# Second product of a graph layer: degrees in blocks of 4 and 8 row tiles, items from row tile 7, parts of 4, 8 and 12 row tiles

## The chip, the cores and the metric

The kernel runs on one core of one Trainium2 chip. The metric is the device time of one execution in microseconds (us). Engines are called PE (matrix products; PEld is its weight load), DVE, ACT and POOL (elementwise work), and SP (which only issues DMAs here).

## The reference, cut to what matters

`x` is 8192 x 128, `adj` (called A) is 8192 x 8192, all in float32.

```python
def _lap_mul(A, x):
    d = 1.0 / jnp.sqrt(jnp.sum(A, axis=-1))
    return d[:, None] * (A @ (d[:, None] * x))

h = jnp.maximum(_layernorm(x), 0.0)
z = leaky_relu(_lap_mul(A, h) @ W1 + b1, 0.1)
sq = jnp.sum(z * z, axis=-1)
d2 = jnp.maximum(sq[:, None] + sq[None, :] - 2.0 * (z @ z.T), 0.0)
S = jnp.exp(-jnp.sqrt(d2 + 1e-10) / 2.0)
S = where(S is among the 4 largest of its row, S, 0.0)
out = x + _lap_mul(S + A, h) @ W2 + b2
```

## The kernel before, in words

There are 64 row tiles of 128 rows, and 16 column groups of 512 columns. A is read from HBM in tiles of 512 x 512 (1 MB), laid out so that a tile is 128 partitions by 2048.

**First pass** (to about 740 us): for each of 16 row blocks the 16 tiles of A are added up by DVE (`add_tile`, L953; the sums of the rows) and, where the scaled rows of h are there already, multiplied by PE (`first_tile`, L1186). Most tiles go through a ring of 8 slots that SP fills. Some tiles are kept for a later product: POOL loads those (`load_kept`, L376) into slots of their own, once PE has used what lay there. In the same stretch of POOL's program stand, for each of 8 groups of rows, `low_rows_of` (L775: the low part of h's rows, x - high(x)), which waits for a product of PE or a copy of ACT, and the store of h to DRAM (L788), which waits for ACT.

**Second stretch** (to about 1080 us): the other tiles of the first product, in split precision (high and low parts), and z.

**Search** (1080 to about 2306 us): for each row tile t, PE makes the 8192 similarities in 8 pairs p = 0 to 7 of 1024 columns each (`similar_to`, L1310 to L1312, six products; at an even pair also the four small products of `norms`, L1302). ACT copies each pair out of PSUM into `v` (`copy_v`, L646). DVE then finds the 8 largest of the row (MAX8, L1077) and their places (FIND_INDEX8, L1083). `v` has room for two row tiles, so the copies of tile t wait for the search of tile t-2.

The second product, (S + A) @ (d h), needs the new degrees d. They are made in blocks of 8 row tiles. When t is a multiple of 8, DVE makes the distances (L1089, L1092) after row tile t-1; POOL keeps the places (L850, at pair 4 of tile t, behind DVE's search of tile t-1); ACT makes the similarities and a root at pairs 2 and 6 of tile t+1 (L685 to L692); DVE makes degrees (L1098 to L1100) and refines the root (L919 to L922). From the tenth row tile after the block's first, "posts" (`scale_stage`, L672; POOL L856) scale 4 row tiles of h each and store them to `hs_dram`; "splits" load them again and make a high and a low part (`hsH`, L681; `hsL`, L864). Both use the one buffer `stage`, which POOL loads when the step before is done with it.

The first 24 row tiles of the second product are made inside the search, as **items**: an item is one row tile of A^T for one column group of 512. There are 384. SP loads an item (256 KB, L471) into a slot of `ringS` once the high and the low part of the item 4 before are made; ACT makes its high part (`high`, L664), POOL its low part (`low`, L840), both 3 items ahead (LEAD), and PE multiplies (`multiply`, L1291 to L1293) behind a pair of the search. Items begin at row tile 12 (FIRST) and follow 24 of every 25 pairs (SKIP). They form 48 groups (3 blocks of 8 row tiles by 16 column groups); the first 16 groups are copied to `acc` by ACT (L696), the other 32 are added by DVE just ahead of a MAX8 (L1111).

```python
        for g in range(FIRST * NP, T * NP):
            if (g - FIRST * NP) % SKIP != SKIP - 1 and len(item_after) < SMALL * GI:
                item_after[g] = len(item_after)
```

**Tail** (from 2306 us): the other 40 row tiles of the second product, the neighbours that the search found (POOL's gathers, L903), W2 and the output.

Of the kernel before, what the change touches and what calls it, by code (L numbers as in the profile page):

```python
# [12 lines left out]
P = 128  # L13
# [9 lines left out]
RS = 4  # L23
HL = 4
LEAD = 3
GI = 8
# [5 lines left out]
FIRST = 12  # L32
SKIP = 25

EARLY = 3
# [4 lines left out]
def gnn_kernel(nc, x, at, W1, b1, W2, b2, out):  # L40
# [9 lines left out]
    GROUPS = NB * C  # L50
    SMALL = EARLY * C
# [6 lines left out]
    with ctx:  # L58
# [59 lines left out]
        hsH = sb("hsH", [P, GI, D], F32R)  # L118
        hsL = sb("hsL", [P, GI, D], F32R)
# [5 lines left out]
        itL = sb("itL", [P, HL, W], F32R, items)  # L125
# [4 lines left out]
        sb("unused", [P, 6 * D])  # L130
# [250 lines left out]

        def group_of(gi):
            return gi // C, gi % C


        item_after = {}
        for g in range(FIRST * NP, T * NP):
            if (g - FIRST * NP) % SKIP != SKIP - 1 and len(item_after) < SMALL * GI:
                item_after[g] = len(item_after)
        pair_of = {i: g for g, i in item_after.items()}  # L390
        assert len(item_after) == SMALL * GI
# [4 lines left out]
        def adds_at(t):  # L396

            return [gi for gi in range(C, SMALL) if pair_of[gi * GI + GI - 1] // NP == t]

        def first_at(g):  # L400

            return [gi for gi in range(C) if pair_of[gi * GI + GI - 1] == g - 2]

        def post_at(t, p):
            b = (t - 10) // BLK
            if (t - 10) % BLK == 0 and 0 <= b < NB - 1 and p in (1, 5):
                return b * 2 + (p == 5)
            return None  # L410

        split_place = {}
        for c in range(2 * SMALL // C):
            need = (c // 2) * (GI * C) + (c % 2) * JT
            g = pair_of[max(need - LEAD, 0)] - (4 if c == 0 else 2 if c == 1 else 0)
            while g in split_place or any(post_at(gg // NP, gg % NP) is not None for gg in (g, g + 1)):
                g += 1
            split_place[g] = c
        stage_order = []
        for g in range(T * NP):  # L420
            if post_at(g // NP, g % NP) is not None:
                stage_order.append(("post", post_at(g // NP, g % NP)))
            if g in split_place:
                stage_order.append(("split", split_place[g]))
        assert [k for what, k in stage_order if what == "split"] == list(range(2 * SMALL // C))
# [19 lines left out]
        def _(sp):  # L445
# [19 lines left out]
            for i in range(SMALL * GI):  # L465
                gi, u = divmod(i, GI)
                b, ib = group_of(gi)
                if i >= RS:
                    sp.wait_ge(hi_ready, i - RS + 1)
                    sp.wait_ge(lo_ready, i - RS + 1)  # L470
                sp.dma_start(ringS[:, i % RS], at[ib, 2 * b + u // JT, :, u % JT, :]).then_inc(s_loaded[i % RS], 16)  # L471
# [35 lines left out]
        def _(act):  # L507
# [158 lines left out]
            def scale_stage(k):  # L666
                order = stage_order.index(("post", k))
                act.wait_ge(dinv2_ready, k // 2 + 1)
                act.wait_ge(st_loaded, 16 * order + 16)
# [5 lines left out]
            def split_stage(c):  # L675
                order = stage_order.index(("split", c))
                act.wait_ge(st_loaded, 16 * order + 16)
                if c >= 2:
                    act.wait_ge(item_done, (c // 2 - 1) * (GI * C) + (C - 1) * GI + (c % 2) * JT + JT)
                half = slice((c % 2) * JT, (c % 2) * JT + JT)  # L680
                act.activation(hsH[:, half], stage[:, :, :], ACT.Copy).then_inc(hsh_ready, 1)  # L681

            def similar(b):
                act.wait_ge(dist_made, b + 1)
                act.activation(dist[:, :, :], dist[:, :, :], ACT.Sqrt).then_inc(rooted, 1)  # L685
                act.wait_ge(rooted, b + 1)
                act.activation(S4[:, b * BLK:(b + 1) * BLK], dist[:, :, :], ACT.Exp,
                               scale=-0.5).then_inc(s_made, 1)

            def degree_root(b):  # L690
                act.wait_ge(deg_in, b + 1)
                act.activation(dinv[:, b * BLK:(b + 1) * BLK], rt[:, 0], ACT.Sqrt).then_inc(deg_out, 1)  # L692

            def start_acc(gi):
                act.wait_ge(item_done, (gi + 1) * GI)
                act.activation(acc[:, gi * W:(gi + 1) * W], ab[gi % 2][:, :], ACT.Copy).then_inc(acc_added, 1)  # L696

            for t in range(1, T):
                for p in range(NP):
# [3 lines left out]
                    b = t // BLK - 1  # L703
                    if t % BLK == 1 and b >= 0 and p == 2:
                        similar(b)
                    if t % BLK == 1 and b >= 0 and p == 6:
                        degree_root(b)
# [5 lines left out]
                    for i in items_at(t, p):  # L713
# [3 lines left out]
                        if i + LEAD < SMALL * GI:  # L717
# [20 lines left out]
            similar(NB - 1)  # L738
            degree_root(NB - 1)
            act.wait_ge(dinv2_ready, NB)  # L740
# [15 lines left out]
        def _(pool):  # L756
# [60 lines left out]
            def stage_free(order):  # L817
                if order == 0:
                    return
                what, k = stage_order[order - 1]  # L820
                if what == "post":
                    pool.wait_ge(st_stored, 16 * k + 16)
                else:
                    pool.wait_ge(hsh_ready, k + 1)
                    pool.wait_ge(hsl_ready, k + 1)

            def load_stage(order):
                what, k = stage_order[order]
                stage_free(order)
# [6 lines left out]
            def low(i):  # L836
                pool.wait_ge(hi_ready, i + 1)
                if i >= HL:
                    pool.wait_ge(item_done, i - HL + 1)
                pool.tensor_tensor(itL[:, i % HL], ringS[:, i % RS], itH[:, i % HL].bitcast(F32),  # L840
                                   ALU.subtract).then_inc(lo_ready, 1)

            order = 0
            for t in range(T):
                for p in range(NP):
                    g = t * NP + p
                    if t % BLK == 0 and t and p == 4:
                        b = t // BLK - 1
                        pool.wait_ge(top_found, t)
                        pool.tensor_copy(I4[:, b * BLK:(b + 1) * BLK], idx8[:, :, 0:TOP]).then_inc(idx_kept, 1)  # L850
# [9 lines left out]
                    if g in split_place:  # L860
                        c = split_place[g]
                        half = slice((c % 2) * JT, (c % 2) * JT + JT)
# [6 lines left out]
                    for i in items_at(t, p):  # L869
# [3 lines left out]
                        if i + LEAD < SMALL * GI:  # L873
# [4 lines left out]
            pool.wait_ge(lo_ready, SMALL * GI)  # L878
            pool.wait_ge(item_done, SMALL * GI)
# [3 lines left out]
            pool.wait_ge(st_stored, 16 * 2 * (NB - 1))  # L883
            pool.dma_start(raw[:, 0:RAW - BLK], hs_rows[:, T - RAW:T - BLK]).then_inc(raw_loaded[0], 16)
            pool.wait_ge(top_found, T)
            pool.tensor_copy(I4[:, (NB - 1) * BLK:NB * BLK], idx8[:, :, 0:TOP]).then_inc(idx_kept, 1)
            pool.wait_ge(raw_scaled, 1)
            pool.dma_start(hs_rows[:, (NB - 1) * BLK:NB * BLK], raw[:, RAW - BLK:RAW]).then_inc(raw_stored, 16)
# [9 lines left out]
            pool.wait_ge(idx_kept, NB)  # L898
# [11 lines left out]
        def _(dve):  # L910
# [159 lines left out]

            def find_max(t):
                if t % BLK == 0 and t:
                    dve.wait_ge(dist_made, t // BLK)
# [3 lines left out]
                dve.max(top8[:, t % BLK], v[:, (t % 2) * N:(t % 2 + 1) * N]).then_inc(maxed, 1)  # L1077

            def find_place(t):
                dve.wait_ge(maxed, t + 1)  # L1080
                if t % BLK == 0 and t:
                    dve.wait_ge(idx_kept, t // BLK)
                dve.max_index(idx8[:, t % BLK], top8[:, t % BLK],  # L1083
                              v[:, (t % 2) * N:(t % 2 + 1) * N]).then_inc(top_found, 1)

            def distances(b):
                if b:
                    dve.wait_ge(s_made, b)
                step(dve.scalar_tensor_tensor(out=dist[:, :, :], in0=top8[:, :, 0:TOP], scalar=-2.0,  # L1089
                                              in1=per_row(sq[:, b * BLK:(b + 1) * BLK], TOP),  # L1090
                                              op0=ALU.mult, op1=ALU.add))
                dve.tensor_scalar(dist[:, :, :], dist[:, :, :], 0.0, DIST_EPS,  # L1092
                                  ALU.max, ALU.add).then_inc(dist_made, 1)

            def degrees(b):
                dve.wait_ge(s_made, b + 1)
                cols = slice(b * BLK, (b + 1) * BLK)
                step(dve.reduce_sum(rt[:, 1], S4[:, cols], AX_X))  # L1098
                step(dve.tensor_tensor(rt[:, 1], rt[:, 1], rowsum[:, cols], ALU.add))
                dve.reciprocal(rt[:, 0], rt[:, 1]).then_inc(deg_in, 1)  # L1100

            def degree_refine(b):
                dve.wait_ge(deg_out, b + 1)
                newton(dinv[:, b * BLK:(b + 1) * BLK], rt[:, 1], rt[:, 0], dinv2_ready)

            def add_group(gi):
                b, ib = group_of(gi)
                dve.wait_ge(item_done, (gi + 1) * GI)
# [4 lines left out]
            for t in range(T):  # L1113
                find_max(t)
                if t % BLK == 0 and t:
                    degrees(t // BLK - 1)
                find_place(t)
                if t % BLK == 0 and t:
                    degree_refine(t // BLK - 1)
                if t % BLK == BLK - 1:  # L1120
                    distances(t // BLK)
# [38 lines left out]
            degrees(NB - 1)  # L1160
            low_rows(slice(half, RAW - BLK), 1)
            degree_refine(NB - 1)
# [14 lines left out]
        def _(pe):  # L1177
# [104 lines left out]
            def multiply(i):  # L1282
                gi, u = divmod(i, GI)
                b, ib = group_of(gi)
                if u == 0 and gi >= 2:
                    pe.wait_ge(acc_added, gi - 1)
                if ib == 0 and u % JT == 0:
# [151 lines left out]
```

## Time and profile before

| | us |
|---|---|
| median of 3 runs | 2816.96 (2815.65 to 2822.37) |
| the profiled execution | 2810.09 |
| its span, first to last instruction | 2808.2 |
| DVE busy | 2451.7 (87%) |
| PE busy | 2580.4 (92%) |
| ACT busy | 1504.8 (54%) |
| POOL busy | 935.2 (33%) |

The profiled execution is 6.9 us below the median. Busy PE counts overlapping products. All rows below are of this one execution; times are counted from the start of its span. A row of a timeline gives start, duration, engine, line, operation, out<-in, shapes, how many in a run, and in brackets how long the engine was idle before and what ended that. A row of windows gives, for a stretch, its length, each engine's busy time and number of instructions, the granted clock of PE (1.00 is 2.4 GHz, 0.50 is 1.2), and the DMA's share and GB/s.

### The profile page before, as it was taken

The numbers are of one execution on the slowest core, as the hardware profiler recorded it, in microseconds if no ns is written. First come the engines' busy times: TensorE is split into PE (matmuls) and PEld (weight loads), VectorE is DVE, ScalarE is ACT, GpSimd is POOL, SyncE is SP. The second block draws the span as 40 slices with busy tenths as digits, with TensorE's granted clock in tenths as the row PEclk, the third lists the DMA queues.
The fourth block names the chain that finished last, engine by engine and source line by source line (L and its number), as shares of the span: only waits on it lengthen the run. The fifth ranks groups of instructions, "written<-read, shape, count | busy, mean of one in ns | idle before, by whom it ended". The sixth has DMA issues, their size and how long they took to land. (4 is left out here: it accounts for less than half of the span.)

```text
span 2808.2 us, 29778 instructions
## 1 busy us (share of the span) xinstructions
PE 2580.4 (92%) x10528; PEld 1785.5 (64%) x10528; DVE 2451.7 (87%) x1468; ACT 1504.8 (54%) x2270; POOL 935.2 (33%) x772
## 2 busy tenths in 40 slices
PE   0569899999999999888999999999999989999998
PEld 0234444444588876656777776767777757787887
DVE  5988899977589997999999999989999997887887
ACT  1112110000387775456676766666666647787886
POOL 0000000000000001004555555555555507888873
PEclk9769899999999999999999999999999999999999
DMA  9998999998699981002333333333333359999997
GB/s 402 409 387 360 381 407 405 411 352 325 253 349 363 350 310 64 1 8 87 107 119 106 125 113 116 108 108 117 106 121 107 106 197 378 372 393 382 394 399 287
DMA packets 149892, 693.86 MB, mean 247 GB/s; under 512 B 20432, under 2 KB 20816, under 8 KB 83184
## 3 DMA queue, kind: packets, MB, share of 16 engines
q1 hardware_dynamic: 132480, 637.59, 59.2%
q0 software_dynamic: 15568, 49.98, 5.0%
q10 hardware_dynamic: 1696, 4.39, 0.4%
q8 instruction: 83, 1.36, 0.2%
q14 instruction: 65, 0.53, 0.1%
HBM read 679.24 MB, written 12.60 MB: 246 GB/s over the span
## 5 line engine op out<-in xcount | busy, mean ns | idle before, releaser
L646 ACT ACTIVATE v<-zz 128x1024 f32<-128x1024 f32 x512 | 523.8, 1025 | 433.9 <-PE zz L1312 389.7
L840 POOL TENSOR_TENSOR itL<-ringS,itH 128x512 fp32r<-128x512 f32 x384 | 493.9, 1294 | 347.3 <-ACT itH L664 345.5
L1077 DVE MAX8 top<-v 128x8 f32<-128x8192 f32 x64 | 555.9, 8686 | 29.3 <-ACT v L646 29.2
L1083 DVE FIND_INDEX8 idx<-top,v 128x8 uint32<-128x8192 f32 x64 | 555.9, 8685 | 0.0
L1133 DVE TENSOR_TENSOR tL<-ringT,tH 128x1024 fp32r<-128x1024 f32 x300 | 367.6, 1266 | 93.3 <-ACT tH L728 89.2
L1310 PE MATMUL zz<-zTH 128*128 128x512 f32 x1024 | 436.9, 427 | 0.0
L1312 PE MATMUL zz<-zTH,zTL 128*128 128x512 f32 x1024 | 407.5, 398 | 0.0
L1311 PE MATMUL zz<-zTL,zTH 128*128 128x512 f32 x1024 | 405.3, 396 | 0.0
L903 POOL DMA_INDIRECT nbr<-hs_dram,I x256 | 335.7, 1311 | 96.4 <-issue 83.3
L728 ACT ACTIVATE tH<-ringT 128x1024 fp32r<-128x1024 f32 x300 | 308.7, 1055 | 75.9 <-DMA ringT<-adj_in 30.5
L1001 DVE TENSOR_TENSOR sL<-v,sH 128x1024 fp32r<-128x1024 f32 x208 | 245.8, 1221 | 39.9 <-ACT sH L584 37.3
L964 DVE TENSOR_TENSOR sums<-sums,ring 128x2048 f32<-128x2048 f32 x97 | 225.6, 2325 | 37.5 <-DMA ring<-adj_in 32.3
L1310 PEld LDWEIGHTS zz<-zTH 128*128 128x128 f32 x1024 | 195.7, 191 | 96.3 <-issue 64.9
L584 ACT ACTIVATE sH<-v 128x1024 fp32r<-128x1024 f32 x208 | 216.6, 1057 | 64.2 <-PE ab L1235 56.6
L964 DVE TENSOR_TENSOR sums<-sums,v 128x2048 f32<-128x2048 f32 x95 | 219.4, 2309 | 30.4 <-DMA v<-adj_in 25.3
L664 ACT ACTIVATE itH<-ringS 128x512 fp32r<-128x512 f32 x384 | 238.3, 621 | 0.0
L1312 PEld LDWEIGHTS zz<-zTH,zTL 128*128 128x128 f32 x1024 | 196.4, 192 | 46.0
L1311 PEld LDWEIGHTS zz<-zTL,zTH 128*128 128x128 f32 x1024 | 196.9, 192 | 32.5
L534 ACT ACTIVATE dinv<-rr 128x4 f32<-128x4 f32 x16 | 3.3, 205 | 355.2 <-DVE rr L947 355.2
L1201 PE MATMUL zz<-one,sums 128*128 128x1 f32 x344 | 62.9, 315 | 129.0 <-DVE sums L964 126.4
L1233 PE MATMUL ab<-sH,hs_high 128*128 128x512 f32 x416 | 168.4, 405 | 5.0 <-DVE sL L1001 3.2
L1291 PE MATMUL ab<-itH,hsH 128*128 128x512 f32 x384 | 153.0, 398 | 20.9 <-POOL itL L840 20.7
(172 smaller groups left out, 4096.2 us busy)
## 6 DMA issues: line engine op xcount, KB each, us to landing
v<-adj_in SPq DMA_DIRECT2D x216, 1024.0 KB, 6.7
ringT<-adj_in SPq DMA_DIRECT2D x160, 1024.0 KB, 7.6
ring<-adj_in SPq DMA_DIRECT2D x112, 1024.0 KB, 10.4
ringS<-adj_in SPq DMA_DIRECT2D x384, 256.0 KB, 3.1
own_tile<-adj_in SPq DMA_DIRECT2D x16, 1024.0 KB, 9.5
kept_z<-adj_in POOLq DMA_DIRECT2D x9, 1024.0 KB, 12.4
acc<-adj_in POOLq DMA_DIRECT2D x7, 1024.0 KB, 9.6
v<-x_in ACTq DMA_DIRECT2D x8, 512.0 KB, 8.8
```

The source lines that it names most:

```text
L646: act.activation(v[:, (t % 2) * N + p * ZP:(t % 2) * N + (p + 1) * ZP], zz[(t * NP + n) % 3][:, :], ACT.Copy).then_inc(v_copied, 1)
L728: act.activation(tH[:, hn % 4], ringT[:, tn % RT, h * HW:(h + 1) * HW], ACT.Copy).then_inc(th_ready, 1)
L840: pool.tensor_tensor(itL[:, i % HL], ringS[:, i % RS], itH[:, i % HL].bitcast(F32), ALU.subtract).then_inc(lo_ready, 1)
L903: pool.indirect_dma_start(nbr[:, t % NE, k], None, hs_dram, bass.IndirectOffsetOnAxis(ap=I4[:, t, k:k + 1], axis=0)).then_inc(nbr_loaded[t ...
L964: dve.tensor_tensor(total, total, tile1(n), ALU.add).then_inc(summed, 1)
L1001: dve.tensor_tensor(sL[:, hn % 4], slot1(m % 4)[:, h * HW:(h + 1) * HW], sH[:, hn % 4].bitcast(F32), ALU.subtract).then_inc(sl_ready, 1)
L1077: dve.max(top8[:, t % BLK], v[:, (t % 2) * N:(t % 2 + 1) * N]).then_inc(maxed, 1)
L1083: dve.max_index(idx8[:, t % BLK], top8[:, t % BLK], v[:, (t % 2) * N:(t % 2 + 1) * N]).then_inc(top_found, 1)
L1133: dve.tensor_tensor(tL[:, hn % 4], ringT[:, tn % RT, h * HW:(h + 1) * HW], tH[:, hn % 4].bitcast(F32), ALU.subtract).then_inc(tl_ready, 1)
L1310: pe.matmul(dst, zTH[:, mine], zTH[:, cols], start=False, stop=False)
L1311: pe.matmul(dst, zTH[:, mine], zTL[:, cols], start=False, stop=False)
L1312: last = pe.matmul(dst, zTL[:, mine], zTH[:, cols], start=False, stop=True)
```

## The change

It does six things.

1. The blocks of degrees are no longer 8 row tiles each: (0 to 4), then six of 8 from 4 to 52, then (52 to 56) and (56 to 64): 9 blocks in place of 8. The work at a block's end now falls at row tiles 4, 12, 20, 28, 36, 44, 52 and 56 in place of 8, 16, ..., 56. The posts of a block stand at its end plus 2 row tiles.
2. Items begin at row tile 7 in place of 12 (FIRST) and follow 7 of every 8 pairs (SKIP 8), so that pair 7 of each row tile has none. They are the same 384 items.
3. They form three parts of 4, 8 and 12 row tiles in place of three of 8; again 48 groups, of which 16 are copied by ACT and 32 added by DVE.
4. `hsH` and `hsL` have room for 12 row tiles in place of 8. The first split takes the stage buffer as the first post leaves it, with no load between.
5. The ring of items has 3 slots in place of 4 (RS), and so has the ring of low parts, `itL` (LL).
6. In the first pass, POOL's `low_rows_of` of a group now stands behind the loads of kept tiles and the store of h of the next group, in place of ahead of them.

The diff, cut to this:

```diff
-RS = 4
+RS = 3
+LL = 3
-GI = 8
+HR = 12
-FIRST = 12
-SKIP = 25
+FIRST = 7
+SKIP = 8
+PARTS = [(0, 4), (4, 12), (12, 24)]
+DEG = [(0, 4)] + [(lo, lo + 8) for lo in range(4, 52, 8)] + [(52, 56), (56, 64)]
...
+        item_list = [(gi, PARTS[gi // C][0] + u) for gi in range(SMALL) for u in range(PER[gi // C])]
...
+        POSTS = (T - BLK) // JT
+        post_place = {}
+        for k in range(POSTS):
+            lo, hi = DEG[deg_of(k)]
+            post_place[(hi + 2) * NP + (1 if k * JT == lo else 5)] = k
...
+        split_place = {FIRST * NP - 5: 0}
...
-            for i in range(SMALL * GI):
-                gi, u = divmod(i, GI)
-                b, ib = group_of(gi)
+            for i, (gi, row) in enumerate(item_list):
+                ib = gi % C
                 if i >= RS:
                     sp.wait_ge(hi_ready, i - RS + 1)
                     sp.wait_ge(lo_ready, i - RS + 1)
...
             for g in range(T // LNG):
-                if g - 1 >= K0:
-                    low_rows_of(g - 1)
                 for n in range(g * C, g * C + C - 1):
                     if n in kept_in:
                         load_kept(pool, n)
...
                 pool.dma_start(h_dram[:, g * LNG:(g + 1) * LNG], h_all[:, g * LNG:(g + 1) * LNG]
                                ).then_inc(h_stored[g % 2], 16)
+                if g - 1 >= K0:
+                    low_rows_of(g - 1)
...
             def low(i):
                 pool.wait_ge(hi_ready, i + 1)
-                if i >= HL:
-                    pool.wait_ge(item_done, i - HL + 1)
+                if i >= LL:
+                    pool.wait_ge(item_done, i - LL + 1)
...
-                    if t % BLK == 0 and t and p == 4:
-                        b = t // BLK - 1
-                        pool.wait_ge(top_found, t)
-                        pool.tensor_copy(I4[:, b * BLK:(b + 1) * BLK], idx8[:, :, 0:TOP]).then_inc(idx_kept, 1)
+                    if t in starts and p == 4:
+                        keep_places(starts[t])
```

Three places of the order. Line numbers move with the change: L840 becomes L884, L850 becomes L890, L856 and L864 become L903 and L911, L775 and L788 become L816 and L827, and L1291 to L1312 become L1342 to L1363.

POOL in the first pass, from the store of h of the fifth group on (`acc` and `kept_z` hold kept tiles, `zTL` the low rows of h). Before:

```order
L788 DMA h_dram<-v 128x1024
L775 TENSOR_TENSOR zTL<-v,hh 128x512
L376 DMA acc<-adj_in 128x2048 x2
L788 DMA h_dram<-v 128x1024
L775 TENSOR_TENSOR zTL<-v,hh 128x512
L376 DMA kept_z<-adj_in 128x2048
```

With the change:

```order
L827 DMA h_dram<-v 128x1024
L382 DMA acc<-adj_in 128x2048 x2
L827 DMA h_dram<-v 128x1024
L816 TENSOR_TENSOR zTL<-v,hh 128x512
L382 DMA kept_z<-adj_in 128x2048
```

The two loads of kept tiles no longer stand behind the low rows.

POOL in the search, from the first load of the stage buffer (`I<-idx` keeps a block's places, `itL` is the low part of an item). Before:

```order
L831 DMA stage<-h_dram 128x512
L850 COPY I<-idx 128x32
L856 DMA hs_dram<-stage 128x4x128
L831 DMA stage<-h_dram 128x512
L856 DMA hs_dram<-stage 128x4x128
L834 DMA stage<-hs_dram 128x4x128
L864 TENSOR_TENSOR hsL<-stage,hsH 128x512
L834 DMA stage<-hs_dram 128x4x128
L864 TENSOR_TENSOR hsL<-stage,hsH 128x512
L831 DMA stage<-h_dram 128x512
L840 TENSOR_TENSOR itL<-ringS,itH 128x512 x38
L850 COPY I<-idx 128x32
```

With the change:

```order
L875 DMA stage<-h_dram 128x512
L890 COPY I<-idx 128x16
L903 DMA hs_dram<-stage 128x4x128
L911 TENSOR_TENSOR hsL<-stage,hsH 128x512
L875 DMA stage<-h_dram 128x512
L884 TENSOR_TENSOR itL<-ringS,itH 128x512 x42
L890 COPY I<-idx 128x32
L884 TENSOR_TENSOR itL<-ringS,itH 128x512 x11
L903 DMA hs_dram<-stage 128x4x128
L875 DMA stage<-h_dram 128x512
L884 TENSOR_TENSOR itL<-ringS,itH 128x512 x4
L903 DMA hs_dram<-stage 128x4x128
```

Items begin after one post and one split in place of two of each; between the two posts of a block stand four low parts, as they do at most posts before.

PE at the end of a row tile, pair 7 and the start of pair 0 of the next (six products of the search, then those of the item, then the norms). Before:

```order
L1310 MATMUL zz<-zTH 128x512
L1311 MATMUL zz<-zTL,zTH 128x512
L1312 MATMUL zz<-zTH,zTL 128x512
L1291 MATMUL ab<-itH,hsH 128x512
L1292 MATMUL ab<-itL,hsH 128x512
L1293 MATMUL ab<-itH,hsL 128x512
L1302 MATMUL zz<-sqrow,negones 128x512 x4
```

With the change:

```order
L1361 MATMUL zz<-zTH 128x512
L1362 MATMUL zz<-zTL,zTH 128x512
L1363 MATMUL zz<-zTH,zTL 128x512
L1353 MATMUL zz<-sqrow,negones 128x512 x4
```

Pair 7 has no item behind it.

## Rows read from the trace of the kernel before

**Rows 1.** Windows: the search from tile 12's MAX8 to tile 61's.

```profile
core 0: us, PE busy (x) PEld busy (x) DVE busy (x) ACT busy (x) POOL busy (x), PEclk, DMA share, GB/s
1309.41:2253.31 943.90, 930.08 (x4274) 678.27 (x4271) 888.30 (x233) 636.29 (x864) 507.28 (x414) 0.99 0.33 111
```

**Rows 2.** Timeline of DVE: MAX8 of tiles 7, 10, 11, 12, 14, 15.

```profile
1215.95 8.68 DVE L1077 MAX8 top<-v 128x8 f32<-128x8192 f32 x1
...
1269.62 8.67 DVE L1077 MAX8 top<-v 128x8 f32<-128x8192 f32 x1
...
1287.01 8.67 DVE L1077 MAX8 top<-v 128x8 f32<-128x8192 f32 x1
...
1309.41 8.70 DVE L1077 MAX8 top<-v 128x8 f32<-128x8192 f32 x1 [4.94 <-ACT v L646]
...
1347.39 8.69 DVE L1077 MAX8 top<-v 128x8 f32<-128x8192 f32 x1 [1.50 <-ACT v L646]
...
1365.69 8.70 DVE L1077 MAX8 top<-v 128x8 f32<-128x8192 f32 x1 [0.82 <-ACT v L646]
```

**Rows 3.** Timeline of PE: pair 0 of tile 17, its item, pair 1.

```profile
1385.64 0.51 PE L1302 MATMUL zz<-sqrow,negones 2*128 2x512 f32 x4
...
1387.57 0.39 PE L1291 MATMUL ab<-itH,hsH 128*128 128x512 f32 x1
...
1388.25 0.39 PE L1310 MATMUL zz<-zTH 128*128 128x512 f32 x1
...
1389.61 0.39 PE L1291 MATMUL ab<-itH,hsH 128*128 128x512 f32 x1
```

**Rows 4.** Waits of PE from 1309.41 to 2253.31: total, times, longest.

```profile
PE ab L1291 <- POOL itL L840: 13.6, 12, 2.4
```

**Rows 5.** Timelines of POOL and PE at tile 16, a block's end.

```profile
1383.25 0.21 POOL L850 COPY I<-idx 128x32 uint32<-128x32 uint32 x1 [6.21 <-DVE idx L1083]
...
1384.73 0.50 PE L1291 MATMUL ab<-itH,hsH 128*128 128x512 f32 x1 [1.15 <-POOL itL L840]
```

**Rows 6.** Timelines of POOL and ACT at a post, tile 26, pair 1.

```profile
1563.70 0.77 POOL L856 DMA_DIRECT2D hs_dram<-stage  x1 [1.55 <-ACT stage L672]
...
1567.36 5.04 POOL L840 TENSOR_TENSOR itL<-ringS,itH 128x512 fp32r<-128x512 f32 x4
...
1568.67 1.03 ACT L646 ACTIVATE v<-zz 128x1024 f32<-128x1024 f32 x1 [1.16 <-PE zz L1312]
1569.59 0.62 ACT L664 ACTIVATE itH<-ringS 128x512 fp32r<-128x512 f32 x1
```

**Rows 7.** The tile ringS, all 384 items: time from issue to landing.

```profile
DMA to landing us min/median/max: 2.9/3.1/4.8
```

**Rows 8.** Timeline of DVE: the last step of refining, tile 8 and tile 24.

```profile
1252.13 0.17 DVE L922 TENSOR_TENSOR dinv<-dinv,rt 128x8 f32<-128x8 f32 x1
...
1557.62 1.28 DVE L922 TENSOR_TENSOR dinv<-dinv,rt 128x8 f32<-128x8 f32 x1
```

**Rows 9.** Timelines of the first pass: PE, POOL, POOL, DVE, PE.

```profile
259.50 3.60 PE L1186 MATMUL zz<-acc,v 128*128 128x512 f32 x8
...
266.68 2.22 POOL L775 TENSOR_TENSOR zTL<-v,hh 128x512 fp32r<-128x512 f32 x1 [32.18 <-PE zz L1186]
268.85 1.09 POOL L376 DMA_DIRECT2D acc<-adj_in  x2
...
274.08 2.29 DVE L964 TENSOR_TENSOR sums<-sums,acc 128x2048 f32<-128x2048 f32 x1 [6.30 <-DMA acc<-adj_in]
...
286.20 6.13 PE L1201 MATMUL zz<-one,sums 128*128 128x1 f32 x28 [5.94 <-DVE sums L964]
```

**Rows 10.** Windows of the first pass, columns as in Rows 1.

```profile
265.00:270.00 5.00, 5.00 (x13) 2.28 (x12) 2.74 (x4) 0.21 (x1) 3.26 (x3) 1.00 0.00 0
270.00:335.00 65.00, 53.60 (x136) 26.92 (x134) 47.16 (x38) 11.87 (x42) 3.30 (x4) 0.89 1.00 415
340.00:735.00 395.00, 390.98 (x992) 180.82 (x992) 334.41 (x211) 31.25 (x90) 13.21 (x10) 0.99 0.93 368
```

More of the change, by code:

```diff
@@ L49, in gnn_kernel @@
     NP = N // ZP
-    GROUPS = NB * C
-    SMALL = EARLY * C
+    ND = len(DEG)
+    SMALL = len(PARTS) * C
+    PER = [hi - lo for lo, hi in PARTS]
+    ITEMS = C * sum(PER)
     RAW = (NB - EARLY) * BLK
@@ L124, in gnn_kernel @@
         itH = sb("itH", [P, HL, W], F32R, items)
-        itL = sb("itL", [P, HL, W], F32R, items)
+        itL = sb("itL", [P, LL, W], F32R, items)
         items.close()
@@ L396, in adds_at, with deg_of @@
         def adds_at(t):
-            return [gi for gi in range(C, SMALL) if pair_of[gi * GI + GI - 1] // NP == t]
+            return [gi for gi in range(C, SMALL) if pair_of[last_item(gi)] // NP == t]
         def first_at(g):
-            return [gi for gi in range(C) if pair_of[gi * GI + GI - 1] == g - 2]
-        def post_at(t, p):
[L407 to L416, printed above, removed]
+            return [gi for gi in range(C) if pair_of[last_item(gi)] == g - 2]
+        starts = {lo: b - 1 for b, (lo, hi) in enumerate(DEG) if b}
+        ends = {hi - 1: b for b, (lo, hi) in enumerate(DEG)}
+        def deg_of(k):
+            return next(b for b, (lo, hi) in enumerate(DEG) if lo <= k * JT < hi)
+        POSTS = (T - BLK) // JT
[3 more added lines that the diff above has]
+            post_place[(hi + 2) * NP + (1 if k * JT == lo else 5)] = k
+        def post_at(t, p):
+            return post_place.get(t * NP + p)
+        SPLITS = PARTS[-1][1] // JT
+        split_place = {FIRST * NP - 5: 0}
+        for c in range(1, SPLITS):
+            need = min(i for i, (gi, row) in enumerate(item_list) if row == c * JT)
+            g = pair_of[need - LEAD]
+            while g in split_place or any(gg in post_place for gg in (g, g + 1)):
                 g += 1
@@ L420, in gnn_kernel, with stage_loads @@
         for g in range(T * NP):
-            if post_at(g // NP, g % NP) is not None:
-                stage_order.append(("post", post_at(g // NP, g % NP)))
+            if g in post_place:
+                stage_order.append(("post", post_place[g]))
             if g in split_place:
                 stage_order.append(("split", split_place[g]))
-        assert [k for what, k in stage_order if what == "split"] == list(range(2 * SMALL // C))
+        assert stage_order[0:2] == [("post", 0), ("split", 0)]
+        assert [k for what, k in stage_order if what == "split"] == list(range(SPLITS))
+        assert [k for what, k in stage_order if what == "post"] == list(range(POSTS))
+        def stage_loads(order):
+            return 16 * (order + 1 if order == 0 else order)
         turn_place = [max(12 + (t * 11) // 5, OWN * (t // JT)) for t in range(T)]
@@ L470, in _ @@
                     sp.wait_ge(lo_ready, i - RS + 1)
-                sp.dma_start(ringS[:, i % RS], at[ib, 2 * b + u // JT, :, u % JT, :]).then_inc(s_loaded[i % RS], 16)
+                sp.dma_start(ringS[:, i % RS], at[ib, row // JT, :, row % JT, :]).then_inc(s_loaded[i % RS], 16)
             def store(g):
@@ L820, in stage_free @@
                 what, k = stage_order[order - 1]
+                if what == "post" or k == 0:
+                    pool.wait_ge(st_stored, 16 * k + 16)
                 if what == "post":
[L822 to L825, printed above, removed]
+                    return
+                pool.wait_ge(hsh_ready, k + 1)
+                pool.wait_ge(hsl_ready, k + 1)
             def load_stage(order):
                 what, k = stage_order[order]
+                if order == 1:
+                    return
                 stage_free(order)
@@ L1069, in _, with slot_of @@
             low_z(C - 1)
+            def slot_of(t):
+                return next(t - lo for lo, hi in DEG if lo <= t < hi)
             def find_max(t):
-                if t % BLK == 0 and t:
-                    dve.wait_ge(dist_made, t // BLK)
+                if t in starts:
+                    dve.wait_ge(dist_made, starts[t] + 1)
                 dve.wait_ge(v_copied, (t + 1) * NP)
@@ L1092, in distances @@
-                dve.tensor_scalar(dist[:, :, :], dist[:, :, :], 0.0, DIST_EPS,
-                                  ALU.max, ALU.add).then_inc(dist_made, 1)
+                step(dve.scalar_tensor_tensor(out=near, in0=top8[:, 0:hi - lo, 0:TOP], scalar=-2.0,
+                                              in1=per_row(sq[:, lo:hi], TOP), op0=ALU.mult, op1=ALU.add))
+                dve.tensor_scalar(near, near, 0.0, DIST_EPS, ALU.max, ALU.add).then_inc(dist_made, 1)
             def degrees(b):
+                lo, hi = DEG[b]
@@ L1096, in degrees @@
+                degree = rt[:, 1, 0:hi - lo]
                 dve.wait_ge(s_made, b + 1)
[L1097 to L1100, printed above, removed]
+                step(dve.reduce_sum(degree, S4[:, lo:hi], AX_X))
+                step(dve.tensor_tensor(degree, degree, rowsum[:, lo:hi], ALU.add))
@@ L1114, in _ @@
                 find_max(t)
-                if t % BLK == 0 and t:
-                    degrees(t // BLK - 1)
+                if t in starts:
+                    degrees(starts[t])
                 find_place(t)
[L1118 to L1121, printed above, removed]
+                if t in starts:
+                    degree_refine(starts[t])
+                if t in ends:
+                    distances(ends[t])
             def low_rows(own, part):
```

123 lines of the change are left out of this document (69 added, 54 removed).

## The prediction

> **What bounds the kernel now.** I read the windows first, to see which stretches the change touches, then the timelines of DVE and PE inside them, then who waits for whom.
>
> In the search two engines take turns. Where there are no items, DVE sets the pace: from one MAX8 to the next are 17.39 us (1287.01 - 1269.62), with no idle time before either [rows 2]. Where there are items, PE sets it: tiles 13 and 14, with 8 items each, take 18.99 us ((1347.39 - 1309.41) / 2), tile 15, with 7, takes 18.30 (1365.69 - 1347.39), and DVE idles 1.5 and 0.82 us for ACT's copy of PE's last pair [rows 2]. So an item costs PE 0.69 us, and with 7 items PE is still slower than DVE, by 0.91.
>
> Tiles 13 to 61 took 943.9 us [rows 1]. They hold 376 items, 16 short of 8 each: 49 x 18.99 - 16 x 0.69 = 919.5. The other 24.4 us, the **excess**, come at the six blocks of degrees in that stretch, 4.1 each. PE's own waits there are 13.6 us, all for POOL's low parts [rows 4]; the rest is slower products after waits and the tiles around them. What holds POOL is shown at tile 16: its copy of the places waits 6.21 us for DVE, the low part behind it is late, and PE idles 1.15 [rows 5].
>
> In the first pass one bubble matters. PE was done with a kept slot at 263.1 (259.50 + 3.60), but POOL issued the loads into it and its neighbour only at 268.85, because the low rows ahead of them waited for PE until 266.68 and took 2.2 [rows 9]. From 265 to 270 the DMA moved nothing [rows 10]. DVE then waited 6.3 us for the load, and PE 5.94 us for DVE's sums [rows 9].
>
> **The change part by part.** I take the search from tile 7's MAX8 to tile 61's: 1215.95 to 2253.31, 1037.4 us before [rows 1, 2].
>
> *Degrees at tile 4.* The block's end moves into the bare stretch. Before, the one at tile 8 stood there: tiles 7 to 9 took 53.67 us where three bare ones take 52.17 [rows 2], so it cost 1.5. The new one adds 1.5 ahead of tile 7. Its first post, at tile 6, and the split behind it stand on ACT and POOL while PE waits for DVE; I cost them at nothing. If that cover failed, the first item would be late by POOL's hold at a post, 1563.70 to 1567.36, 3.7 us [rows 6].
>
> *Start of the items.* The first items are not made ahead: MAX8 of tile 12 had 4.94 us of idle time before it, the tile before none [rows 2]. That moves to tile 7 unchanged: 4.9.
>
> *More even items.* Before, 5 tiles (7 to 11) ran bare, and 50 ran at nearly 8 items. Now tiles 7 to 60 have 7 items and tile 61 has 6: 53 x 18.30 + 17.61 = 987.5 from tile 7's MAX8 to tile 61's. Up to here 1.5 + 4.9 + 987.5 = 993.9, which is 43.5 less than 1037.4, but without any excess.
>
> *Excess, the copies of places.* Seven fall among items now (tiles 12 to 56), not six. The low part that waits at pair 4 belonged to pair 7's item; with pair 7 bare it belongs to the next tile's pair 0, so PE needs it 1.93 us later (1387.57 - 1385.64, [rows 3]). The tile is shorter by 0.69, so tile 16's wait of 1.15 becomes 1.15 + 0.69 - 1.93 = nothing; the longest before, 2.4 [rows 4], becomes 0.5 to 1.2. I take 0.5 each, 3.5; the ends are 0 and 7 x 1.2 = 8.4.
>
> *Excess, the posts with a ring of 3.* A post holds POOL while its store lands; then four low parts run in a row from 1567.36, 1.26 each [rows 6]. With 3 slots the load of the fourth item waits for the first of them (1568.62), and lands 3.1 later, at 1571.7 [rows 7]; ACT made that high part at 1569.59 [rows 6]. So ACT stands 2.1 us. What reaches PE is less: the norms that need an even pair's copy come an item and an odd pair after it, 0.68 + 1.36 + 0.69 = 2.73 [rows 3], and the copy takes 1.03 [rows 6], which leaves 1.7. I take 0.5 for each of 13 posts, 6.5; the ends are 0 and 13 x 2.1 = 27. Between posts the ring is long enough: a slot's round is 0.62 + 1.26 + 3.1 = 5.0 us for three items [rows 6, 7], and three items take PE 18.30 x 3 / 7 = 7.8. `itL` with 3 slots asks for the product of the item 3 before, which stands behind the pair whose copy the high part follows; I cost it at nothing, covered by that copy and high part (1.65).
>
> *Rest of the excess.* 2 us for the five later splits and for the first fill of a ring of 3. The parts leave 16 copies and 32 adds as they were. Sum of the excess: 3.5 + 6.5 + 2 = **12**; ends 3 and 28 (seven blocks at today's 4.1). Search: 43.5 - 12 = **31.5 us less**.
>
> *First pass.* The two loads now go out at 263.1, 5.7 earlier, into the bubble; landing 5.2 after the issue as before (274.08 - 268.85), the first comes at 268.3, when DVE has just become free (267.8) [rows 9]. Two tiles are 2.1 MB, 5 us at the 415 GB/s that the full DMA moved until 335 [rows 10]; that stretch is one load after another, so it ends 5 earlier. From 340 to 735 PE is busy 391 of 395 us, so nothing later eats it [rows 10]. The low rows, and the stores that they stand behind now, have no hurried reader. **5 us less**; the ends are 0 and 5.7.
>
> Sum: 36.5 less. The profiled execution took 2810.1, so 2773.6; its runs' median is 6.9 higher, 2817.0, and from there the forecast is **2780.5**.
>
> *A rule that speaks against it.* DVE's last refining step took 0.17 us at tile 8, with no items beside it, and 1.28 at tile 24, among POOL's low parts [rows 8]. The Trainium skill (SBUF — State Buffer, "Who interferes with whom") says that a DVE instruction with two SBUF inputs is held for the whole of a GpSimd instruction that reads SBUF; the trace agrees, with 1.1 us of difference. By that rule every block end now stands beside low parts but the first.
>
> **The rivals.**
>
> *Blocks cost what they cost now.* The excess stays 4.1 at each of seven, 28.5 in place of 12: for it speaks that DVE, ACT and POOL wait for one another in a ring there; against it the bare pair 7. 2797; chance 0.20.
>
> *DVE becomes the bound.* Its busy time was 18.13 us a tile (888.3 / 49) [rows 1], only 0.17 under 18.30. If four refining and degree steps of each block are held 1.1 us beside low parts, that is 4.4 x 7 = 31, less 54 x 0.17 = 9 of room: 22 more, 2802. Against it: 18.13 already holds six such blocks. This is where the page's rule would be felt most. Chance 0.10.
>
> *The short ring stops ACT, and PE with it (slower).* If an item's load behind a post or a copy lands as late as the slowest did, 4.8 [rows 7], ACT stands 3.8 us at each of 20 places, and if the 1.7 of room is used up already (an add, or DVE's delay), PE pays it all: 76 + 2 in place of 12, 2847. It is slower from 2.4 us a place on (48.5 / 20). For it: 3 slots leave no load in reserve. Against it: the median landing is 3.1, and low parts are all that PE waited for in the 944 us, never a copy [rows 4]. Chance 0.04.
>
> *The first pass gains nothing*, because the row blocks behind 286 take back what is gained: 2785.5, still faster. It goes with any of the others.
>
> **How the numbers follow.** Forecast 0.66, the three rivals 0.20, 0.10 and 0.04. Range: the excess at 3 and a gain of 5.7 give 2771; runs differ by as much as the profiled one from its median, so 2766 below; above, the first two rivals with no gain in the first pass end at 2802 to 2807, so 2803. About 0.3% (8.5 us) can be told from no change. Faster by more: forecast, first rival and most of the second, 0.93; the same 0.03; slower 0.04.
>
> **What would show it.** Right: MAX8 18.30 apart in tiles with items, from tile 8 on; tile 61's MAX8 some 36 us earlier than 2253; PE's waits for low parts well under 13.6; the DMA busy at 265 to 270, and PE's wait at 286 nearly gone. Wrong: ACT waiting for `ringS` by more than 2 us a post; PE waiting for ACT's copies; DVE without idle time in the second part.

## The result, and the profile after

The changed kernel took 2773.28 us (median of 4 runs, 2769.22 to 2777.19), the kernel before 2819.52 beside it: a ratio of 0.984, 95% interval 0.9824 to 0.9856. Its profiled execution took 2769.2 us (span 2767.4), 40.9 less than the profiled execution before.

From the two traces, by stretch (us; the search runs from the first MAX8 to the end of the last FIND_INDEX8):

| | before | after | difference | forecast |
|---|---|---|---|---|
| ahead of the search | 1094.2 | 1088.8 | -5.4 | -5 |
| tile 0's MAX8 to tile 7's | 121.8 | 128.9 | +7.2 | +6.4 |
| tile 7's MAX8 to tile 61's | 1037.4 | 996.2 | -41.1 | -37.9 |
| from there to the end | 554.9 | 553.4 | -1.5 | 0 |

The first pass. These are windows (columns as in [rows 10]; the last one is the search from tile 7's MAX8 to tile 61's):

```profile
core 0: us, PE busy (x) PEld busy (x) DVE busy (x) ACT busy (x) POOL busy (x), PEclk, DMA share, GB/s
265.00:270.00 5.00, 5.00 (x13) 2.13 (x13) 4.63 (x4) 0.21 (x1) 1.05 (x2) 1.00 0.61 226
270.00:335.00 65.00, 56.87 (x156) 28.73 (x155) 51.82 (x40) 11.88 (x42) 5.30 (x5) 0.90 1.00 411
...
1217.76:2214.00 996.24, 994.72 (x4593) 723.61 (x4592) 976.81 (x257) 681.09 (x913) 512.74 (x420) 1.00 0.31 107
```

and these are rows of the timelines of POOL, DVE and PE:

```profile
265.53 1.05 POOL L382 DMA_DIRECT2D acc<-adj_in  x2 [28.95 <-PE zz L1237]
...
270.60 2.29 DVE L1010 TENSOR_TENSOR sums<-sums,acc 128x2048 f32<-128x2048 f32 x1 [0.94 <-DMA acc<-adj_in]
...
281.98 3.35 PE L1252 MATMUL zz<-one,sums 128*128 128x1 f32 x27
```

The two kept loads now go out when PE's use of the slot ends (264.98 in this execution), not after the low rows; the DMA moves 226 GB/s where it moved nothing [rows 10]; DVE waits 0.94 us where it waited 6.3, and PE starts the row sums at 281.98 without the idle 5.94 us ahead of them [rows 9].

The search. MAX8 of tiles 7, 8, 9 and 61 in DVE's timeline:

```profile
1217.76 8.70 DVE L1126 MAX8 top<-v 128x8 f32<-128x8192 f32 x1 [5.66 <-ACT v L682]
...
1236.07 8.70 DVE L1126 MAX8 top<-v 128x8 f32<-128x8192 f32 x1 [0.82 <-ACT v L682]
...
1254.38 8.69 DVE L1126 MAX8 top<-v 128x8 f32<-128x8192 f32 x1 [0.81 <-ACT v L682]
...
2214.00 8.69 DVE L1126 MAX8 top<-v 128x8 f32<-128x8192 f32 x1
```

Tiles with 7 items stand 18.31 apart here, from tile 8 on, and DVE idles 0.8 us ahead of each. Later, with the adds, it idles less: 19.4 us in the 54 tiles of the window (996.24 - 976.81), 0.36 a tile. PE is the slower engine, by little. The waits of PE and of ACT from 1217.76 to 2214.00 (total, times, longest):

```profile
PE ab L1342 <- POOL itL L884: 1.3, 3, 0.4
```

```profile
ACT itH L700 <- DMA ringS<-adj_in: 33.8, 20, 2.4
```

PE's waits for low parts fell from 13.6 us to 1.3 [rows 4], and its granted clock in that window is 1.00. ACT waits 20 times for an item to land, which it had not done before. Tile 20, where a block of degrees ends, in POOL's, PE's and DVE's timelines:

```profile
1456.68 0.21 POOL L890 COPY I<-idx 128x32 uint32<-128x32 uint32 x1 [7.49 <-DVE idx L1132]
...
1458.19 0.50 PE L1342 MATMUL ab<-itH,hsH 128*128 128x512 f32 x1 [0.42 <-POOL itL L884]
...
1475.95 1.27 DVE L968 TENSOR_TENSOR dinv<-dinv,rt 128x8 f32<-128x8 f32 x1
```

POOL waits for DVE's search as before, 7.49 us, but PE stands only 0.42, behind the norms and products of the next tile's pair 0. It stands so at three of the seven blocks, and by more than 0.2 us at none of the others. DVE's refining step is held by POOL as in [rows 8], 1.27 us.

A post at tile 14, pair 1, in ACT's and POOL's timelines:

```profile
1336.88 3.81 POOL L884 TENSOR_TENSOR itL<-ringS,itH 128x512 fp32r<-128x512 f32 x3
1342.08 1.29 POOL L884 TENSOR_TENSOR itL<-ringS,itH 128x512 fp32r<-128x512 f32 x1 [1.39 <-ACT itH L700]
...
1341.37 0.63 ACT L700 ACTIVATE itH<-ringS 128x512 fp32r<-128x512 f32 x1 [1.67 <-DMA ringS<-adj_in]
```

With a ring of 3 only three low parts run in a row where four did [rows 6]; the fourth item's load waits for the first of them, and ACT waits 1.67 us for it.

### The profile page after: what moved, and what is told of

Same layout as the page of the kernel before. It is cut to its first block and busy times, and to the rows that moved or that the text cites. A ratio compares the mean times of both kernels' runs of the same rounds, so it can differ in the third digit from the quotient of the medians.

```text
span 2767.4 us, 29794 instructions
## 1 busy us (share of the span) xinstructions
PE 2565.4 (93%) x10528; PEld 1776.0 (64%) x10528; DVE 2452.2 (89%) x1477; ACT 1507.1 (54%) x2275; POOL 938.1 (34%) x772
## 5 line engine op out<-in xcount | busy, mean ns | idle before, releaser
L884 POOL TENSOR_TENSOR itL<-ringS,itH 128x512 fp32r<-128x512 f32 x384 | 494.2, 1294 | 389.7 <-ACT itH L700 382.8
L1363 PE MATMUL zz<-zTH,zTL 128*128 128x512 f32 x1024 | 404.4, 395 | 0.0
L1010 DVE TENSOR_TENSOR sums<-sums,ring 128x2048 f32<-128x2048 f32 x97 | 225.6, 2326 | 36.5 <-DMA ring<-adj_in 31.5
L1363 PEld LDWEIGHTS zz<-zTH,zTL 128*128 128x128 f32 x1024 | 194.3, 190 | 44.9
L1285 PE MATMUL ab<-sL,hs_high 128*128 128x512 f32 x416 | 164.3, 395 | 0.0
## 6 DMA issues: line engine op xcount, KB each, us to landing
kept_z<-adj_in POOLq DMA_DIRECT2D x9, 1024.0 KB, 13.6
```

Of the source, the lines that this page charges most:

```text
L884: pool.tensor_tensor(itL[:, i % LL], ringS[:, i % RS], itH[:, i % HL].bitcast(F32), ALU.subtract).then_inc(lo_ready, 1)
L1010: dve.tensor_tensor(total, total, tile1(n), ALU.add).then_inc(summed, 1)
L1363: last = pe.matmul(dst, zTL[:, mine], zTH[:, cols], start=False, stop=True)
```

## The experiments

The theory: the gain of the search is that 7 items a tile keep PE just above DVE's pace everywhere, and that the bare pair 7 hides POOL's late low parts; the first pass's 5 us are the filled bubble. The rivals: the early start itself pays; the place of the bare pair is nothing; the ring of 3 has a price, or has none.

Execution differs from execution by several us in the first pass and the tail: from the end of the last FIND_INDEX8 to the end were 501.1 to 513.3 us in the twelve traces of this case, all of one and the same code there. So small differences are read in the search alone.

**The first pass's reorder alone**, in the kernel before:

```diff
-                if g - 1 >= K0:
-                    low_rows_of(g - 1)
                 for n in range(g * C, g * C + C - 1):
...
+                if g - 1 >= K0:
+                    low_rows_of(g - 1)
```

> The kernel before with part 6 alone (POOL's low rows behind the loads of kept tiles and the store of h). Theory, the bubble is filled by the two kept loads and everything behind keeps it: the first MAX8 starts at 1088.8 in place of 1094.2, and the time is 5.4 us less, a ratio of 0.998; the DMA is busy from 265 to 270, and PE's wait of 5.9 us for the sums at 286 is gone. Rival, the row blocks behind take the gain back: first MAX8 at 1094, ratio 1.000.

**And the changed kernel without it** (the same lines back in their place):

> The changed kernel with the low rows back ahead of the kept loads. Theory, the two halves of the change add up: first MAX8 at 1094.2, from there on as in the changed kernel, 5.4 us more than it (some 2774.6 where its profiled execution took 2769.2), a ratio to the kernel before of 0.987. Rival, the parts interact: a difference of 0 or of over 8 us.

Measured: alone, a ratio of 0.9975 (0.9957 to 0.9992); without it, 0.9872 (0.9852 to 0.9891), 0.3% above the changed kernel's 0.984. With the reorder alone, the window (columns as in [rows 10]) in which the DMA had idled:

```profile
265.00:270.00 5.00, 5.00 (x13) 2.21 (x12) 4.00 (x5) 0.21 (x1) 0.41 (x1) 1.00 0.79 318
```

and PE's timeline at the start of the row sums:

```profile
280.81 1.40 PE L1201 MATMUL zz<-one,sums 128*128 128x1 f32 x12
```

Without it, the same window:

```profile
265.00:270.00 5.00, 5.00 (x13) 2.27 (x12) 1.96 (x1) 0.03 (x1) 3.28 (x3) 1.00 0.14 25
```

and PE's timeline:

```profile
284.95 1.23 PE L1252 MATMUL zz<-one,sums 128*128 128x1 f32 x5 [5.52 <-DVE sums L1010]
```

The bubble and PE's wait go and come with the reorder. Counted from the end of PE's last product from the kept slot, the row sums start 23.1 and 22.7 us later in the two traces without the reorder, and 17.0 in each of the ten with it: 5.7 to 6.1 us at this place. The first MAX8 itself is a worse witness: 1092.0 with it alone, 1090.3 without it. Over all traces it stands at 1086.5 to 1092.0 with the reorder and at 1090.3 and 1094.2 without, 3.6 us between the means. The mechanism is shown, and both ratios lie on the side of 5 us; that it is 5.4 and not 4 or 8 is not settled by them.

**Items from tile 7, but behind 24 of 25 pairs:**

```diff
-SKIP = 8
+SKIP = 25
```

> The changed kernel with items behind 24 of 25 pairs (SKIP 25), still from row tile 7. Theory, the gain is evenness and not the early start: 50 tiles with nearly 8 items (18.82 us) and 5 bare ones at the end (17.39) from tile 7's MAX8 to tile 61's make 919.5 + 87 = 1006.5 in place of 987.5, and with pair 7 taken again PE waits 1 to 2.4 us at each of the seven copies of places: 19 us more than the changed kernel for the first, 7 to 15 for the second, so 2795 to 2804, most of the gain in the search lost. Rival, the early start itself pays: within 5 us of the changed kernel's 2769.

Measured: 2813.92 us, a ratio of 0.9984 (0.9969 to 1.0). The forecast was too low by 10 us or more, but on the theory's side: the early start by itself gives nothing. The edit takes away two things at once, the 7 items a tile and the bare pair 7; this run can't tell which of them counts. From tile 7's MAX8 to tile 61's were 1034.1 us, 38 more than in the changed kernel. PE's waits in that stretch:

```profile
PE ab L1342 <- POOL itL L884: 16.1, 13, 1.9
PE zz L1353 <- ACT v L682: 8.6, 4, 3.3
```

The second row is that of the bare tiles at the end, where ACT's copies, and PE behind them, wait for DVE.

**Items as before the change**, all else as changed:

```diff
-FIRST = 7
-SKIP = 8
+FIRST = 12
+SKIP = 25
```

> The changed kernel with items as before the change, from row tile 12 and behind 24 of 25 pairs; parts, blocks of degrees, ring of 3 and first pass as changed. Theory, the spread of the items is the whole gain of the search: from tile 12's MAX8 to tile 61's 940 to 955 us, as in the kernel before (943.9) and with 12 to 20 us of PE's waits for low parts; time 2800 to 2815. Rival, the smaller first block and the parts give something of their own: under 930 us.

Measured: 2811.62 us, 0.9977 (0.9959 to 0.9995). From tile 12's MAX8 to tile 61's were 945.1 us, where the kernel before took 943.9 [rows 1] and the changed kernel 904.6; PE's waits there:

```profile
PE ab L1342 <- POOL itL L884: 16.3, 14, 2.4
```

So the smaller first block, the parts and the ring of 3 bring nothing by themselves; the time is lower by about what the reorder alone gave. The first block is what lets items begin at tile 7.

**Another pair left bare**, as many items a tile:

```diff
-            if (g - FIRST * NP) % SKIP != SKIP - 1 and len(item_after) < ITEMS:
+            if (g - FIRST * NP) % SKIP != 3 and len(item_after) < ITEMS:
```

> The changed kernel with pair 3 of each row tile bare in place of pair 7; as many items a tile. Theory, the bare pair behind pair 4's low part is what took PE's waits at the copies of places away: they come back, 1.2 to 2.4 us at each of seven ends, and the posts at pair 5 lose the same room; 8 to 20 us more than the changed kernel, with 10 us or more of waits of PE for low parts. Rival, the place of the bare pair is nothing and only the 7 items a tile count: within 3 us of the changed kernel.

Measured: 2806.11 us, 0.995 (0.9933 to 0.9967): 33 us more than the changed kernel, more than expected; 31.0 of it in the search. PE's waits from tile 7's MAX8 to tile 61's:

```profile
PE ab L1342 <- POOL itL L884: 19.0, 12, 3.2
```

The other half is the clock. PE's timeline at the end of tile 20, and the window behind that wait:

```profile
1457.21 0.80 PE L1342 MATMUL ab<-itH,hsH 128*128 128x512 f32 x1 [2.43 <-POOL itL L884]
1457.80 0.63 PE L1343 MATMUL ab<-itL,hsH 128*128 128x512 f32 x1
...
1464.63 0.39 PE L1362 MATMUL zz<-zTL,zTH 128*128 128x512 f32 x1
```

```profile
1457.00:1463.80 6.80, 6.59 (x17) 4.54 (x18) 6.80 (x1) 1.88 (x3) 3.91 (x4) 0.50 0.38 129
```

After the wait of 2.43 us the granted clock is 0.50 (1.2 GHz) for 6.8 us, and a product takes 0.63 us in place of 0.39. Six such stretches, 34 us in all, lie between tiles 20 and 58; the changed kernel has none there. At half the clock they lose 17 us of work. With the 19.0 of waits that makes 36 us, of which 31.4 show from tile 12's MAX8 to tile 61's (936.0 against 904.6).

This run parts what the two before it had mixed. From tile 7's MAX8 to tile 61's are 1027.6 us, 1037.4 in the kernel before and 996.2 in the changed one: 7 items a tile keep 9.7 of the 41.1 us when another pair is bare, and the other 31.4 hang on the place of the bare pair.

**A ring of 2:**

```diff
-RS = 3
+RS = 2
```

> The changed kernel with 2 slots for items in place of 3. A slot's round is 0.62 + 1.26 + 3.1 to 3.2 = 5.0 to 5.1 us for two items, and PE takes 5.2 for two. Theory, the ring has no room left: ACT waits for items at nearly all of the 384, over 150 us in all; PE feels it at the posts and copies first, waits for low parts of 10 us and more with the half clock behind them, 15 to 45 us more than the changed kernel. Rival, ACT's waits never reach PE, as with 3 slots: within 4 us of it.

Measured: 2865.02 us, 1.0169 (1.0144 to 1.0194): slower than before the change, and 92 us above the changed kernel, twice what was expected; 78 of it in the search. From tile 12's MAX8 to tile 61's, ACT and then PE:

```profile
ACT itH L700 <- DMA ringS<-adj_in: 283.8, 236, 6.9
```

```profile
PE zz L1353 <- ACT v L682: 33.8, 35, 1.9
PE ab L1342 <- POOL itL L884: 5.6, 7, 1.5
```

PE suffers by another way than expected: it waits for ACT's copies, since ACT stands in front of an item with the copy of the next pair behind it. These 39.4 us of waits, and 22 lost in twelve stretches at half the clock (44 us at 0.50), make 62 of the 68 by which this stretch is longer (973.1 against 904.6). So the slower rival of the prediction describes something real, one slot further on.

**A ring of 4 again**, with 3 slots for high parts so that both fit:

```diff
-RS = 3
-HL = 4
+RS = 4
+HL = 3
```

> The changed kernel with 4 slots for items again and 3 in place of 4 for their high parts (so that both fit). Theory, the short ring stops ACT (33.8 us in 20 waits for items in the changed kernel) but hardly PE: ACT's waits for items go to nothing, and the search from tile 12's MAX8 to tile 61's, 904.6 us, gets 0 to 5 us shorter. Rival, the stretched products around the posts come from that ring: all of the 7 us of tiles over 18.31 go. Other rival, a high part now has to wait for the product of the item 3 before it: ACT waits for PE at every item, and the search gets longer.

Measured: 0.9825 (0.9804 to 0.9846), not to be told from the changed kernel by time. All of ACT's waits in that stretch:

```profile
ACT v L682 <- PE zz L1363: 276.4, 344, 1.7
ACT v L682 <- DVE idx L1132: 2.6, 2, 1.5
ACT itH L700 <- PE ab L1344: 1.4, 4, 0.4
```

No wait for an item is left, and the search is 1174.8 us in place of 1177.4. But 0.9 of these 2.6 lie ahead of tile 7's MAX8, where the changed kernel's own two traces differ by 0.8. So 33.8 us of ACT's waits cost some 2 us: 1.7 from tile 12's MAX8 to tile 61's (902.95 against 904.63).

By PE's own pace, from the last product of one tile to that of the next: the tiles behind a block's second post (15, 31, 39, 47 and 55) took 18.65 to 18.88 in the changed kernel and take 18.31 here, so their stretch is the ring's. The tiles of these posts (14, 22, 30, 38, 46 and 54, 18.61 to 18.74) and those behind a block's end (21, 29 and 53, 19.02 to 19.06) stay as they were; tile 23 goes from 18.59 to 18.97 and tile 57 from 18.41 to 18.78.

What stretches the tiles stands in PE's timeline of the changed kernel. A wait of 0.1 us stands in no view of waits, but it shows in the time from one start to the next. First POOL and PE at tile 14 (a post), then PE at the start of tile 15, then an item and norms of tile 21 where nothing is late:

```profile
1333.21 0.77 POOL L903 DMA_DIRECT2D hs_dram<-stage  x1 [1.32 <-ACT stage L708]
...
1337.75 0.40 PE L1363 MATMUL zz<-zTH,zTL 128*128 128x512 f32 x1
1338.24 0.50 PE L1342 MATMUL ab<-itH,hsH 128*128 128x512 f32 x1
...
1345.28 0.79 PE L1353 MATMUL zz<-sqrow,negones 2*128 2x512 f32 x4
...
1460.14 0.39 PE L1363 MATMUL zz<-zTH,zTL 128*128 128x512 f32 x1
1460.37 0.39 PE L1342 MATMUL ab<-itH,hsH 128*128 128x512 f32 x1
...
1461.14 0.51 PE L1353 MATMUL zz<-sqrow,negones 2*128 2x512 f32 x4
```

Where nothing is late the item starts 0.23 us behind the search's last product, and the four norms take 0.51. At tile 14 the item starts 0.49 behind it: the post holds POOL from 1333.21, and the low part that PE needs begins only at 1336.88. With the ring of 4 it is 0.50, so the ring has no part in that. At tile 15 the norms take 0.79. They are ordered behind ACT's copies, and ACT stood for an item just before; with the ring of 4 they take 0.51 there. And the wait of 0.42 at the block's end of tile 20 puts the item 0.82 behind (1457.37 to 1458.19), not 0.23.

**The first items ahead.** The high and low parts of the first three items are made at pairs 5, 6 and 7 of tile 6:

```diff
+                    k = g - (FIRST * NP - LEAD)
+                    if 0 <= k < LEAD:
+                        high(k)
                     for i in items_at(t, p):
-                        if i == 0:
-                            for k in range(LEAD):
-                                high(k)
...
+                    if 0 <= k < LEAD:
+                        low(k)
```

> The changed kernel, with the high and low parts of the first three items made at pairs 5, 6 and 7 of tile 6, in place of all three at pair 0 of tile 7. Theory, the 5.7 us that PE and DVE wait at tile 7 are the time to make the first low part: PE runs through, DVE goes on without a gap at tile 7, and PE is the slower one again from tile 9; tile 9's MAX8 stands 37 us behind tile 7's start of 1212 in the changed kernel's trace, 5.5 to 7.5 us less in all, 2762 for the profiled execution. Rival, ACT's two parts more at tile 6 or the split at pair 3 hold the copies and the gap stays: no gain.

Measured: 0.9834 (0.981 to 0.9858); by time not to be told apart; by the trace the mechanism is the expected one. MAX8 of tiles 7 and 8:

```profile
1211.36 8.70 DVE L1126 MAX8 top<-v 128x8 f32<-128x8192 f32 x1
1229.67 8.70 DVE L1126 MAX8 top<-v 128x8 f32<-128x8192 f32 x1 [0.82 <-ACT v L682]
```

Tile 7's gap of 5.66 us is gone, and the search takes 1172.5, 5.0 less, where 5.5 to 7.5 were expected.

**Both together, and the changed kernel once more beside it:**

> The changed kernel with the first three items ahead (tile 6) and with 4 slots for items and 3 for their high parts. Theory, the two gains add up in the search: from the first MAX8 to the end of the last FIND_INDEX8 1177.4 us in the changed kernel, 2.6 less by the ring and 5.0 less by the first items, so 1169.9; 7.6 us less in all, a ratio of 0.981 to the kernel before. Rival, they overlap: 1172 or more.

> The changed kernel once more beside it, to tell what one execution differs from another by: the search from the first MAX8 to the end of the last FIND_INDEX8 within 1 us of 1177.4, and what differs lies in the first pass and the tail, where the DMA sets the pace; ratio 0.984.

Measured: both together 0.9832 (0.9812 to 0.9851), the changed kernel 0.9851 (0.9832 to 0.9869). The search took 1167.8 us with both, 9.6 less than 1177.4, where the two gains add up to 7.6, and 1176.8 in the changed kernel's second execution. So its search repeats to 0.7 us; of the time, first pass and tail move more than this gain (the tail was 504.1 and 507.6 here, 501.1 in the first trace). The version with both is the best of the search; that its time beats the changed kernel's (2770.53 to 2774.54) is not settled by these runs.

## Why the prediction was right or wrong

*Degrees at tile 4*: forecast 1.5; tile 6's MAX8 stands 105.8 us behind tile 0's, where six bare tiles take 104.3: 1.5.

*Start of the items*: forecast 4.9, measured 5.66. The run with the first items ahead shows that it was avoidable.

*More even items*: 987.5 of the 996.2 us from tile 7's MAX8 to tile 61's, as worked out. The runs with 24 of 25 pairs, begun at tile 7 or at tile 12, give the whole gain back, but they lack the bare pair 7 too. The run with pair 3 bare has the even items alone, and keeps 9.7 of 41.1 us. So the larger part of the gain hangs on the place of the bare pair, and the smaller part comes with evenness alone; a bare pair 7 without even items was not run. The first rival had priced the lack of that bare pair at 28.5 - 12 = 16.5 us; it is 31.4.

*The excess* was the term that was off: 12 forecast, 996.2 - 987.5 = 8.7 measured. By PE's own pace 7.3 of it stand in the tiles around blocks' ends and posts. The copies of places were to cost 3.5: the tiles behind the seven ends lie 2.6 over 18.31, some 0.7 at three of them and 0.1 at four. The posts were to cost 6.5, all through the short ring, and this is the step that missed. The ring's way is there: ACT stands 1.67 to 2.11 us behind posts, 2.1 forecast, and the next norms come late, by 1.5 us in six tiles: a little of two of the signs of being wrong. But the tiles behind the second posts lose 2.7 in all, and the fourth slot brought back 1.7, net of what tiles 23 and 57 lose with it. The tiles of the posts lose another 2.0, whatever the ring, as POOL's hold makes a low part late; the forecast had this hold, but gave it no term among items. The last 1.4 are 18.31 for 18.30 a tile, 0.4, and a delay of some 1.0 at tile 61's MAX8, which stands directly behind an add of DVE.

*First pass*: forecast 5; the bubble is filled and PE's wait ahead of the row sums is gone in each of the ten traces with the reorder, and by the profiled pair it is 5.4.

The sum of the terms gave 36.5, the profiled pair 40.9: 3.3 from the excess, 0.4 from the first pass, 1.5 from the tail, less 0.8 at the start. The median moved 46: the profiled execution lies 9.4 below its kernel's median before the change and 4.1 after it. Where these 5 us more lie is not shown; single executions differ by as much in the first pass and the tail. The range's lower bound, 2771 less 6.9, is 2764 and not 2766; nothing hangs on it.

*The rivals.* Blocks did not cost what they cost before: 8.7 in place of the rival's 28.5. With another pair bare they would have: with pair 3, waits of 19.0 us and the clock's loss came back, and the excess was 1027.6 - 987.5 = 40.1, more than the rival had. That rival took over the whole excess of 24.4 of the kernel before, in which two stretches at half the clock (10.2 us) had lost 5; with pair 3 bare six such stretches lost 17.

DVE did not become the bound: it was busy 976.81 of 996.24 us. The rival had four steps of each block held 1.1 us; measured are 1.1 to 1.2 us a block in all, as one long hold at four blocks and two shorter ones at three. The Trainium skill (SBUF — State Buffer, "Who interferes with whom") states that a DVE instruction with two SBUF inputs contends with a GpSimd instruction that reads SBUF; the trace agrees, 1.27 us for a step of 0.17. DVE had little room for more: 0.36 us a tile on the mean, and 0.03 in tile 21.

The slower rival needs a ring of 2.

## What to carry to other kernels

Where two engines take turns as the slower one, side work should be spread so that the one that carries it stays just above the other's pace all the way; starting it earlier without thinning it gave nothing here. Gaps in such a spread belong right behind the place where a helper engine is late: one bare pair a tile, in one place rather than another, was worth 31 us of the search. A wait of the matrix engine should be priced with the clock that follows it, and a ring is best judged by a slot's round against the pace of its user: 5 us against 7.8 cost some 2 us in all, 5 against 5.2 cost 78 in the search. And a wait too short for a list of waits shows in the time from one start to the next.

## What the runs showed of the hardware that was not expected

The granted clock of PE fell to 1.2 GHz behind waits of some 2 us in the middle of busy stretches: with pair 3 bare, all three waits of 2.43 us and the one of 3.24 were followed by 3.4 or 6.8 us at 0.50, of the three of 1.83 us two. The waits of 0.42 us in the changed kernel were followed by none. In between it is not settled: a wait of 1.15 us at the block's end of tile 16 was followed by 3.4 us at 0.50 in the run with the reorder alone, and by none in the kernel before.

The tail, whose code is the same in all twelve traces and in which the DMA is busy for 0.96 of the shortest and 0.95 of the longest, took 501.1 to 513.3 us; in two executions of the changed kernel it took 501.1 and 507.6, while their searches took 1177.4 and 1176.8.
